# Prefetching token rows three experts ahead, with the gathers issued before an expert's last addition

**Trace summary.** One profiled execution on the slowest core, in us unless ns is written; L12 is line 12 of the kernel. 1 busy time (PEld: TensorE's weight loads), 2 busy tenths in 40 slices (PEclk: granted clock), 3 DMA queues, 4 the chain that ended last, 5 costly groups with the idle time before them and its releaser, 6 DMA issues. The chain is left out here.

```text
span 1104.1 us, 20504 instructions
## 1 busy us (share of the span) xinstructions
PE 957.2 (87%) x5314; PEld 725.9 (66%) x5315; DVE 661.7 (60%) x1484; ACT 614.9 (56%) x1519; POOL 463.4 (42%) x414
## 2 busy tenths in 40 slices
PE   4897999989898987689898778988889887998998
PEld 3775766667666755467676566766667666776775
DVE  2576888888887866558445444454444544454546
ACT  2476776867677656333356454554555554465631
POOL 3623425545545450260343333543435433444444
PEclk9998999999999998689899888998999988999999
DMA  7440100000000001345377655766777765767565
GB/s 260 146 184 1 58 11 11 21 1 21 1 20 1 21 1 59 99 81 127 104 179 197 184 176 159 188 188 157 188 201 161 197 174 157 196 162 197 112 195 201
DMA packets 67382, 132.39 MB, mean 120 GB/s; under 512 B 7672, under 2 KB 9720, under 8 KB 67312
## 3 DMA queue, kind: packets, MB, share of 16 engines
q1 hardware_dynamic: 45696, 86.34, 23.3%
q0 software_dynamic: 21616, 45.24, 20.5%
HBM read 95.38 MB, written 36.18 MB: 119 GB/s over the span
## 5 line engine op out<-in xcount | busy, mean ns | idle before, releaser
L956 PE MATMUL psS<-wsplit,xT_hi 128*128 (+1 forms) x808 | 269.5, 415 | 4.0 <-DVE xT_lo L1659 2.6
L646 POOL DMA_INDIRECT sum_rows<-orow,probsT x85 | 136.2, 1603 | 277.3 <-ACT orow L1266 191.6
L956 PEld LDWEIGHTS psS<-wsplit,xT_hi 128*128 128x128 f32 x808 | 150.9, 196 | 44.2 <-issue 13.1
L1654 DVE TENSOR_TENSOR wsplit<-wbuf,wsplit (+1 forms) x204 | 131.9, 687 | 59.4 <-ACT wsplit L1246 59.3
L956 PE MATMUL psS<-wsplit,xT_lo 128*128 (+1 forms) x404 | 161.6, 400 | 0.0
L971 PE MATMUL psS<-wsplit,hidT_hi 128*128 (+1 forms) x404 | 145.1, 442 | 1.7 <-DVE hidT_lo L1708 1.7
L1188 ACT ACTIVATE probs<-psS,nmax 128x256 f32<-128x256 f32 x256 | 117.8, 480 | 28.0 <-DVE nmax L1551 28.0
L743 PE MATMUL psS<-ident,xrows 128*128 128x128 f32 x404 | 66.7, 290 | 63.6 <-DMA xrows<-xn_scratch,probsT 60.0
L1659 DVE TENSOR_TENSOR xT_lo<-psS,xT_hi 128x512 fp32r<-128x512 f32 x101 | 69.6, 689 | 85.7 <-ACT xT_hi L1251 85.5
L1246 ACT ACTIVATE wsplit<-wbuf (+1 forms) x204 | 117.9, 627 | 0.8
L640 POOL DMA_INDIRECT xrows<-xn_scratch,probsT x85 | 91.4, 1075 | 48.2 <-issue 21.6
(11 more groups left out here) (207 smaller groups left out, 1804.9 us busy)
## 6 DMA issues: line engine op xcount, KB each, us to landing
wbuf<-in_L_ffn_w SPq DMA_DIRECT2D x32, 1024.0 KB, 6.6
wbuf<-in_L_ffn_w SPq DMA_DIRECT2D x32, 512.0 KB, 8.5
sum_rows<-xn SPq DMA_DIRECT2D x10, 512.0 KB, 6.1
x_all<-in_x SPq DMA_DIRECT2D x8, 512.0 KB, 3.4
xn_scratch<-xn SPq DMA_DIRECT2D x16, 256.0 KB, 2.0
xrows<-xn_scratch SPq DMA_DIRECT2D x16, 256.0 KB, 4.0
wbuf<-sum_rows SPq DMA_DIRECT2D x8, 512.0 KB, 8.3
out_rows<-x_all SPq DMA_DIRECT2D x16, 256.0 KB, 2.3
```

What stands on the lines that cost most here:

```text
L646: pool.indirect_dma_start(out=sum_d, out_offset=bass.IndirectOffsetOnAxis(ap=rows_to[:, col:col + 1], axis=0), in_=orow[:, buf, :], in_off ...
L956: mm = pe.matmul(psG1, xT, w[:, cols], start=start, stop=stop)
L1654: dve.tensor_tensor(lo, raw, hi, ALU.subtract).then_inc(w_split, 1)
```

**Starting point.**

| | before |
|---|---|
| median of 3 | 1103.14 us (1098.7 to 1106.55) |
| profiled execution: its own time / its span | 1106.49 us / 1104.1 us |
| mean granted TensorE clock | 0.944 |
| busy: TensorE, VectorE, ScalarE, GpSimd | 87%, 60%, 56%, 42% of the span |
| gathers (L640) | 85, mean 1075 ns to issue |
| additions (L646) | 85, mean 1603 ns to issue |
| gathers, issue to landing, 560 to 1000 us | 3.5 / 5.6 / 8.4 us (min, median, max) |
| TensorE matmuls in all | 957.2 us busy, x5314 |

**Task.**

```python
h = _rmsnorm(hidden_states, norm_w)
x = h.reshape(-1, Hd)                                  # 2048 x 512, f32
topk_w, topk_ids = jax.lax.top_k(softmax(x @ gate_w.T), 4)
buf = zeros((E, C, 512)).at[sorted_eid, pos].set(x[tok], mode='drop')   # E = 32, C = 512
g, u = jnp.split(jnp.einsum('ech,ehf->ecf', buf, w13), 2, axis=-1)
eo = jnp.einsum('eci,eih->ech', silu(g) * u, w2)       # I = 256
routed = zeros_like(x).at[tok].add(eo[sorted_eid, pos] * weight)
shared = silu(x @ shared_gate_w) * (x @ shared_up_w) @ shared_down_w
out = residual + routed + shared
```

**Modification.** There are now two sets of row buffers for tiles 0 and 1: even experts use two new buffers (columns 4 and 5), odd experts columns 0 and 1; tiles 2 and 3 of all experts share columns 2 and 3 as before. After the middle additions of expert e, GpSimd gathers tiles 0 and 1 of expert e + 3 (it waits until tile 1 of expert e + 1 is transposed), and tiles 2 and 3 of expert e + 2 if it has them (it then waits until the last tile of expert e + 1 is transposed); only then comes the last addition of expert e. VectorE builds a list of the rows of each expert's last tile once, so that the last addition needs no branch. TensorE's loop over experts goes by pairs, since the buffer set depends on the parity. The diff, cut to its core:

```diff
+        xrows_odd = sb("xrows_odd", [P, 2, D])
...
-        rows_in = [sem(f"rows_in{c}") for c in range(CH)]
+        rows_in = [sem(f"rows_in{c}") for c in range(CH + 2)]
...
+        def rows_buf(col):
+            return xrows[:, col, :] if col < CH else xrows_odd[:, col - CH, :]
+
+        def base_col(even, c):
+            return CH + c if even else c
...
             def gather(e, c):
                 col = e * CH + c
+                buf = base_col(e % 2 == 0, c) if c < 2 else c
...
+            def extra_gathers(e, rows_used):
 
                 def third():
+                    pool_wait(xt_done, rows_used)
                     gather(e, 2)
 
                 def third_and_fourth():
+                    third()
                     gather(e, 3)
...
+            def gathers_ahead(e, before):
+
+                if e + 3 < E:
+                    pool_wait(xt_done, before + 3)
+                    for c in range(2):
+                        gather(e + 3, c)
+                if e + 2 < E:
+                    extra_gathers(e + 2, before + 2 + more[e + 1])
+                if e + 3 < E:
+                    more[e + 3] = steps_after_first(e + 3)
...
             for e in range(E):
                 pool_wait(orow_ready, before + 2)
-                add_rows(e, 0, FIRST)
+                add_tile(e, 0, FIRST)
                 middle_rows(e, before)
                 before = pool.snap(before + more[e] + 1, min_val=SF * CH - 1, max_val=(SF + E) * CH)
-                if e < E - 1:
-                    pool_wait(xt_done, before + 2)
-                    if e < E - 2:
-                        gather(e + 2, 0)
-                    extra_gathers(e + 1, more[e + 1])
+                gathers_ahead(e, before)
                 pool_wait(orow_ready, before + 1)
-                by_tiles(more[e], lambda: add_rows(e, 1, LAST), lambda: add_rows(e, 2, LAST), lambda: add_rows(e, 3, LAST))
-                if e < E - 2:
-                    pool_wait(xt_done, before + 3)
-                    gather(e + 2, 1)
-                    more[e + 2] = steps_after_first(e + 2)
+                add_rows(rows_to_last[:, e:e + 1], LAST)
                 middles_landed(e)
                 pool_wait(orow_stored[FIRST], 16 * (e + 1))
                 pool_wait(orow_stored[LAST], 16 * (e + 1))
...
+            expert(0, True, 1, first=True)
+            with pe.Fori(0, (E - 2) // 2) as pair:
+                expert(2 * pair + 1, False, pair + 1)
+                expert(2 * pair + 2, True, pair + 2)
+            expert(E - 1, False, E // 2, last=True)
...
+            def last_lists():
+
+                by_tile = psP[:, 0, 0, :].rearrange("p (e c) -> p e c", c=CH)
+                dve.tensor_copy(tiles_of_rows, by_tile).then_inc(last_step, 1)
...
+                dve.tensor_tensor(rows_to_last, to_third, tiles_of_rows[:, :, 1], ALU.add).then_inc(last_rows_ready, 1)
```

More of the change, by code:

```diff
@@ L249, in adaln_moe_kernel @@
         rows_to = probsT[:, 1, 1, 1, P:2 * P].bitcast(I32)
+        rows_to_last = probsT[:, 1, 1, 0, P:P + E].bitcast(I32)
+        third_tile, fourth_tile = onehot[:, 0, 0, :], onehot[:, 0, 1, :]
+        tiles_of_rows = onehot[:, 1, :, :].rearrange("p k e -> p (k e)").rearrange("p (e c) -> p e c", c=CH)
+        to_third, to_fourth = onehot[:, 0, 2, :], onehot[:, 0, 3, :]
         scat_to = sb("scat_to", [P, NT, TOPK], I32)
@@ L318, in adaln_moe_kernel @@
         scat_ready, meta_ready, scattered, tab_loaded, tabT_ps, idx_ready = (sem(n) for n in ("scat_ready", "meta_ready", "scattered", "tab_loaded", "tabT_ps", "idx_ready"))
-        rows_in = [sem(f"rows_in{c}") for c in range(CH)]
+        rows_in = [sem(f"rows_in{c}") for c in range(CH + 2)]
+        tiles_known, last_step, last_rows_ready = sem("tiles_known"), sem("last_step"), sem("last_rows_ready")
         w_loaded = sem("w_loaded")
@@ L639, in gather, with add_rows, add_tile, by_tiles @@
                 col = e * CH + c
+                buf = base_col(e % 2 == 0, c) if c < 2 else c
                 pool.indirect_dma_start(
[L641 to L645, removed]
+                    out=rows_buf(buf), out_offset=None, in_=xn_d,
+                    in_offset=bass.IndirectOffsetOnAxis(ap=rows_from[:, col:col + 1], axis=0)).then_inc(rows_in[buf], 16)
+            def add_rows(to, buf):
                 pool.indirect_dma_start(
-                    out=sum_d, out_offset=bass.IndirectOffsetOnAxis(ap=rows_to[:, col:col + 1], axis=0),
+                    out=sum_d, out_offset=bass.IndirectOffsetOnAxis(ap=to, axis=0),
                     in_=orow[:, buf, :], in_offset=None, compute_op=ALU.add).then_inc(orow_stored[buf], 16)
-            def by_tiles(more_steps, two, three, four):
+            def add_tile(e, c, buf):
+                add_rows(rows_to[:, e * CH + c:e * CH + c + 1], buf)
+            def by_tiles(more_steps, third, third_and_fourth):
                 with pool.If(more_steps > 1):
                     with pool.If(more_steps > 2):
-                        four()
+                        third_and_fourth()
                     with pool.Else():
-                        three()
+                        third()
                 with pool.Else():
[L657 to L662, removed]
+                    pass
+            def extra_gathers(e, rows_used):
                 def third():
+                    pool_wait(xt_done, rows_used)
                     gather(e, 2)
                 def third_and_fourth():
-                    gather(e, 2)
+                    third()
                     gather(e, 3)
-                by_tiles(more_steps, nothing, third, third_and_fourth)
+                by_tiles(more[e], third, third_and_fourth)
             def steps_after_first(e):
@@ L679, in first_middle @@
                     pool_wait(orow_ready, before + 3)
-                    add_rows(e, 1, MID1)
+                    add_tile(e, 1, MID1)
                 def both_middles():
@@ L684, in both_middles @@
                     pool_wait(orow_ready, before + 4)
-                    add_rows(e, 2, MID2)
-                by_tiles(more[e], nothing, first_middle, both_middles)
+                    add_tile(e, 2, MID2)
+                by_tiles(more[e], first_middle, both_middles)
             def middles_landed(e):
@@ L700, in _ @@
             more = {}
             for c in range(2):
-                pool_wait(xt_done, (SF - 1) * CH + c + 1)
                 gather(0, c)
-            more[0], more[1] = steps_after_first(0), steps_after_first(1)
-            pool_wait(xt_done, SF * CH)
-            extra_gathers(0, more[0])
+            for e in range(3):
+                more[e] = steps_after_first(e)
+            pool_wait(xt_done, (SF - 1) * CH + 2)
+            for c in range(2):
+                gather(1, c)
+            extra_gathers(0, SF * CH)
@@ L707, in _ @@
             before = SF * CH - 1
+            pool_wait(xt_done, before + 3)
             for c in range(2):
-                pool_wait(xt_done, SF * CH + c + 1)
-                gather(1, c)
+                gather(2, c)
+            extra_gathers(1, before + 2 + more[0])
+            pool_wait(last_rows_ready, 1)
             for e in range(E):
                 pool_wait(orow_ready, before + 2)
-                add_rows(e, 0, FIRST)
+                add_tile(e, 0, FIRST)
                 middle_rows(e, before)
@@ L961, in step_rows @@
                 wait(pe, loaded[c], 16 * count)
-                transposes(psXT, xrows[:, c, :]).then_inc(xt_done, 1)
+                transposes(psXT, rows_buf(c)).then_inc(xt_done, 1)
             def step_down(k, w):
@@ L987, in rest, with weights, first_product @@
                 step_hidden(k)
[L989 to L994, removed]
+            def weights(e, even):
+                return wsplit[:, 1 if even else 0, :], PIECES * (e + 2)
+            def first_product(k, e, even):
+                w, split = weights(e, even)
                 step_gate_up(k, w, split)
@@ L1002, in shared, with expert @@
                 rest(k, k - 1, nxt, w)
-            def expert(e, first, last):
+            def expert(e, even, count, first=False, last=False):
                 before, s, more_steps = steps_of(pe, e)
-                w, split = weights(e)
-                w_before = wsplit[:, e % 2, :]
-                rest(s, before, (1, e + 1), w_before)
+                w, split = weights(e, even)
+                w_before = wsplit[:, 0 if even else 1, :]
+                rest(s, before, (base_col(even, 1), count), w_before)
                 step_gate_up(s + 1, w)
@@ L1023, in expert @@
                 k = s + more_steps
-                rest(k, before + more_steps, (0, SF + 1, rows_shared) if last else (0, e + 2), w, split)
-                first_product(k + 1, e + 1)
+                nxt = (0, SF + 1, rows_shared) if last else (base_col(not even, 0), count if even else count + 1)
+                rest(k, before + more_steps, nxt, w, split)
+                first_product(k + 1, e + 1, not even)
```

(25 more changed lines are left out.)

**Estimate beforehand.** TensorE was taken to set the time over the routed experts, with GpSimd's added work just fitting. Minus 50 us of waits for rows and 8 us of clock, together 58 us off 1103, gave 1045 us, range 1028 to 1070.

**After the run.** Run time went down by 3.6%.

| | before | changed |
|---|---|---|
| median | 1100.92 us (1098.14 to 1106.55, 4 runs) | 1064.2 us (1055.36 to 1065.68, 4 runs) |
| ratio to before | | 0.9644, 95% interval 0.9575 to 0.9712 |
| span profiled | 1104.1 us | 1063.4 us |
| mean granted clock | 0.944 | 0.951 |
| TensorE waits for gathered rows, from 420 us on | 60.0 us, 28 times | 4.2 us, once |

What follows compares the result with a forecast made beforehand.

Steps and rivals of the forecast that it cites:

- Nearly all waits for rows go, minus 50 us: TensorE over the routed experts: gathers issued a whole expert earlier remove nearly all 60.0 us of waits for rows, minus 50 us.
- The 10 us kept for third and fourth tiles: TensorE's waits for gathered rows: 10 us of the 60.0 us stay, as buffers of these tiles are not doubled.
- A part of the lower clock comes back, 8 us: TensorE's granted clock, lower where it waited: with fewer waits, 8 us comes back over the whole stretch.
- GpSimd's round of a two-tile expert is 10.0 us against 10.8 us of TensorE; it just fits: GpSimd, per two-tile expert: two gathers, landing and next addition take 10.0 us, within two TensorE steps, 10.8 us.
- its term for the landing: GpSimd's round of a two-tile expert: 5.5 us for an addition to land before the next, out of 10.0 us.
- Gathers that wait for the last tile of expert e + 1 hold back the addition behind them: GpSimd, in the slower case: such gathers delay additions and GpSimd falls behind; part of the path to 1125 us.
- the way to the other side: Strongest case for a slower kernel: late additions and held-back gathers put GpSimd behind, 1125 us; chance of slower 0.05.
- ScalarE waits for output buffers and TensorE for it: In the slower case, with GpSimd behind: 2.5 us for each of 32 experts, returning all 58 us and 22 more.
- the 80 us that would have made the kernel slower: Slower case's loss at 2.5 us for each of 32 experts: all 58 us gained and 22 more, 1125 us.
- Additions land later as DMA gets denser: DMA, in the slower case: its share is already 0.64 to 0.74, so additions land later; part of the path to 1125 us.

**Why the prediction came near, and which of its steps missed.**

The forecast was 1045 us (1028 to 1070) and the kernel took 1064.2 us, 36.7 us under before where 58 us had been expected. The main cause of the gain is the earlier issue of the gathers: TensorE's waits for gathered rows fell from 60.0 us to 4.2 us, and with the new buffers, loops and list kept but the gathers issued as before the kernel took 1106.7 us, ratio 0.9999. The main cause of what is missing is that the gathers stand ahead of an expert's last addition, whose landing the next expert waits for: with the last addition issued ahead of them, and nothing else moved, it took 1033.7 us, ratio 0.9320 for 0.9644.

- "Nearly all waits for rows go, minus 50 us": right, and a little small. The 10 us kept for third and fourth tiles were not needed; only the very first gather is still waited for.
- "A part of the lower clock comes back, 8 us": right in kind. From 480 to 1000 us the granted clock rose from 0.93 to 0.96, and to 0.98 with the last addition first; windows at 0.84 and 0.87 became 0.96 and 1.00. The Trainium skill, "TensorE: Matmul & The Clock Gate", Part 1, says that the throttled state is the default and that activity releases it; the windows agree, 134 matmuls in 40 us at 0.87 and 183 at 1.00. Both gains together were mis-sized downwards: with the order out of the way the earlier gathers are worth 73 us (1106.7 us with the gathers as before, 1033.7 us with the last addition first, on one chip), not 58.
- "GpSimd's round of a two-tile expert is 10.0 us against 10.8 us of TensorE; it just fits": this is the step that failed, by its term for the landing. First additions followed each other in 11.7 to 12.9 us (596.28, 609.20, 620.88, 633.00 us), where the experts took 10.2 to 10.8 us once no addition had to wait for the one before. The prediction put 5.5 us between a last addition and the next first; it was 7.2 to 8.4 us. The 5.5 us were read from an expert of three tiles whose last addition went out 7.3 us ahead of the next load of weights. In the old kernel's own trace the last addition of a two-tile expert, 3.3 us behind a load, had 8.0 us to the next (600.40 to 608.44 us); the 17 of its kind landed after 5.7 to 9.1 us, the 15 without a load just ahead after 4.5 to 5.0 us. Part of it is the two gathers' place: with a 2.9 us GpSimd operation there instead of them the round took 11.4 us and the kernel 1033.9 us, with the two gathers there 12.4 us and 1041.2 us. So it is not GpSimd's time for them that costs.
- "Gathers that wait for the last tile of expert e + 1 hold back the addition behind them": named, but only as the way to the other side, with no share in the likeliest case. It is real and the larger part of the loss. In the loop over the experts GpSimd waits five times, 21.5 us in all, for TensorE to leave the row buffer of a third or fourth tile. With a second set of buffers for those tiles, so without that wait, the kernel took 1043.7 us: 20.5 us of the 30.5 by the medians, 26 of 36 by the ratios. With those gathers moved behind the addition it took 1041.2 us.
- "ScalarE waits for output buffers and TensorE for it": this is how the loss reached TensorE: 49.4 us of ScalarE's waits for landed additions, where before there were none in its list, in one place 9.6 us at a stretch, during which TensorE stood 7.4 us. It was far from the 80 us that would have made the kernel slower: TensorE's waits for the hidden values and that one for ScalarE came to 27.8 us, against 4.0 us before.
- "Additions land later as DMA gets denser": not as a matter of the mean share. With the sums of odd experts in a second tensor (left out of the output), so that no expert waits for the landing of the one before, the same rows are added and gathered and the kernel took 1023.3 us at a DMA share of 0.75 against 0.73. But the moment counts: in the changed kernel the seven last additions issued within 2.1 us behind a load of weights landed after 7.0 to 10.1 us, the other 25 after 4.7 to 7.5 us.

What stays open: that the two gathers of tiles 0 and 1 cost by their packets ahead of the addition's is inferred from four rounds, not isolated. Of what the wait for a third or fourth tile costs, it was not separated how much is the hold itself, how much the bunching of additions behind it, and how much that the late additions then meet the loads of weights; no run moved those loads.

**What to carry to other kernels.**

On an in-order issuing engine, an instruction for later work costs what it waits for, more than what it takes: put a prefetch whose buffer may still be in use behind whatever others wait for, here a read-modify-write whose landing gates the next one. Look for the chain that runs through a landing (issue, landing, next issue); a cheap operation put ahead of it is free as long as the engine was idle there, and a wait put ahead of it is not. Size such a chain from rows of the same case (here a two-tile expert with weights in flight, 8.0 us) and not from the one row in which it was short (three tiles and no load near, 5.5 us), and look at which other transfers a later issue will meet.

**What the runs showed of the hardware.**

- In the changed kernel it takes from 5.7 to 11.1 us from the issue of an expert's last addition (an accumulating indirect DMA of 128 rows of 2 KB) until the next expert's first addition, which waits for its landing, starts. Issued at the same moment as a load of weights, such additions landed after 9.3 and 10.1 us; with the load 6.6 us later they landed after 4.7 and 4.8 us. The Trainium skill, "DMA: Bandwidth & Descriptors", "Anatomy of one DMA — SWDGE (gpsimd) path", gives about 2.0 us plus bytes over 436 GB/s for one DMA; by that an estimate for 256 KB is 2.6 us. The trace differs: of the 85 additions of the changed kernel the shortest landing was 4.5 us, the median 5.7 us, the longest 10.1 us.
- One hold of 4.2 us ahead of a last addition was followed by three rounds with landings of 8.4, 9.3 and 10.1 us, and a window with 138 matmuls where the kernel without the hold has 175.
- GpSimd can compute while it stands for rows: 29 operations of 2.9 us in front of the last addition left the time as it was (1033.9 us for 1033.7, ratio 0.9311 for 0.9320).
